# A graph transformer with a top-2 expert layer: experts' addresses from one weight tile, one block without a barrier, and the second normalisation at another place of ScalarE's step

## The chip, the cores and the metric

The kernel runs on one core of a Trainium2 chip. The metric is device time of one execution in microseconds (us). Three runs of the kernel before are known, and one further execution was profiled; the rows below come from that one. The engines are TensorE (PE for its matmuls, PEld for its weight loads, and a q behind either, as in PEldq, for what its sequencer itself executes), VectorE (DVE), ScalarE (ACT), GpSimd (POOL) and the queue of SyncE (SPq), which here only issues DMA transfers.

## What is computed

```python
x = x + gnn(layernorm(x), adj)        # x: 64 graphs of 128 nodes, 128 features, float32
x = x + ffn(layernorm(x))

def gnn(h, adj):                      # two attention layers of 4 heads under the mask adj > 0
    h0 = mha(h, Wq0, Wk0, Wv0)
    h1 = mha(concat(h, h0), Wq1, Wk1, Wv1)
    return relu(concat(h, h0, h1) @ Wout + bout)

def ffn(x):                           # 8 experts of width 256, the two best of each node, unweighted
    _, idx = top_k(x @ Wg + bg, 2)
    mask = one_hot(idx, 8).sum(axis=-2)
    h = gelu(einsum('td,edh->teh', x, W1) + b1)
    y = einsum('teh,ehd->ted', h, W2) + b2
    return einsum('ted,te->td', y, mask)
```

## The kernel before

**Graph part.** 64 graphs are worked off as 32 units of two. Each unit passes through pieces of work (`rows_x`, `qkv0`, `scores0`, `probs0`, `sums0`, the same with 1, `output`), and every engine has a table that says in which order it does these pieces in a step, and how many steps each unit lags behind: `ORDER` for TensorE, `ACT_ORDER`, `DVE_ORDER`, `POOL_ORDER`, `SP_ORDER`. An engine works its table off in order; semaphores join the engines. Pieces in `PAIRED` are done for four graphs together (a group j, of 16), so only every second step, and the program repeats itself every two steps. The text calls two steps a pair.

**From the attention to the experts.** For a group, DVE leaves mean and variance `mv` (L836) of the sum of input and attention output. POOL's `root2` works out `root` and `shift` from them (L505 to L514). ACT's `high2` normalises the rows to `xn` (L680, four instructions) and copies them to float16 in `pay` (L684); POOL's `low2` puts the remainder beside it (L525). Then SyncE issues four transposing transfers `x2T<-pay` (L379), and TensorE's `gate` multiplies them with the gate weights (L294, `bX<-wg_hi,x2T`) in the second step of the pair. DVE takes the two best experts, which name one of 28 classes (pairs of experts). TensorE's `ranks` counts the members of each class, ACT copies the counts to `rk` (L691), and POOL's `book` (L540 to L564, here under the name "ranks" in `POOL_ORDER`) gives every row a slot. In the next step `scatter` (L578) writes the four graphs' rows to `slots` in device memory with four indirect transfers. `book` works on a group that is one behind that of `low2` in the same step.

**Expert part.** After a barrier of all engines, a second block begins. Every 128 slots are a tile of rows with one pair of experts; there are 91. SyncE reads the tiles' pairs (`tab<-slots`, L1123), then for each tile issues a transposing transfer `xrT<-slots` (L1129), and for every fourth also `rows<-slots` (L1135). TensorE's `first(i)` does 12 matmuls of 128 x 128 x 128 (L294, `bQ`, `bV` or `bO` `<-xrT,w_hi` or `w_lo`), ACT four gelus (L1161), DVE splits the result into a high and a low part (L1176, L1178), TensorE's `second(i)` does 2 matmuls for the bias (L1225) and 12 for the output (L1238), DVE adds the rows (L1189), and POOL scatters the tile to `out` (L1145). `second(i)` stands two tiles behind `first(i)`. Which expert's weights a matmul reads is decided at run time: a register of TensorE's queue holds four tiles' pairs (L1096, loaded every fourth tile), and between the matmuls instructions of its sequencer shift, mask and add to make addresses.

Of the kernel before, what the change touches and what calls it, by code (L numbers as in the profile page):

```python
# [18 lines left out]
AX = mybir.AxisListType  # L19

P = 128
# [13 lines left out]
PAIRED = ("gate", "ranks", "root2", "high2", "low2", "slots", "scatter")  # L35
# [3 lines left out]
ACT_ORDER = (("rows_x", 0), ("scores1", 2), ("qkv0", 0), ("probs1", 2), ("rows_h0", 1), ("scores0", 0), ("ranks", 5),  # L39
             ("high2", 3), ("qkv1", 1), ("rows_h1", 2), ("probs0", 0))  # L40
DVE_ORDER = (("qkv1", 2), ("rows_h1", 3), ("probs0", 1), ("scores1", 2), ("rows_x", 0), ("output", 3),
             ("sums0", 1), ("qkv0", 0), ("probs1", 2), ("slots", 6), ("gate", 4), ("scores0", 0), ("rows_h0", 1), ("sums1", 2))
POOL_ORDER = (("rows_x", -1), ("root2", 3), ("low2", 3), ("ranks", 5), ("scatter", 6))
# [25 lines left out]
def gnn_moe_kernel(nc, x, adj, Wq0, bq0, Wk0, bk0, Wv0, bv0, Wq1, bq1, Wk1, bk1, Wv1, bv1,  # L69
# [33 lines left out]
    with ExitStack() as ctx:  # L103
# [12 lines left out]
        brows = sb("brows", [6 + NB1, P])  # L116
        bcols = sb("bcols", [P, 6 + NB1])
        bq = [bcols[:, 0:1], bcols[:, 1:2]]
# [15 lines left out]
        staged = sb("staged", [P, 2 * E * HID])  # L134
        w1_f = staged[:, 0:E * HID].rearrange("p (e h) -> p e h", e=E)
        w2_f = staged[:, E * HID:2 * E * HID].rearrange("p (e c d) -> p e c d", e=E, c=NC)
        b1_pair = sb("b1_pair", [P, E, E, 2 * NC])
        b2_part = [sb(f"b2_part{k}", [B2_ROWS, E, D], BF16) for k in range(2)]
        b2_rest = sb("b2_rest", [B2_ROWS, E, D])
        b2_rows = sb("b2_rows", [P, E, D], BF16)  # L140
        w1_hi = sb("w1_hi", [P, E, HID], F16)
        w1_lo = sb("w1_lo", [P, E, HID], BF16)
        w2_hi = sb("w2_hi", [P, E, NC, D], F16)
        w2_lo = sb("w2_lo", [P, E, NC, D], BF16)
# [28 lines left out]
        ab = sb("ab", [P, G, 2])  # L173
# [22 lines left out]
        gnn = ctx.enter_context(ExitStack())  # L196

        def ring(depth, name, shape, dt=F32):
            return [gnn.enter_context(nc.sbuf_tensor(f"{name}_{r}", shape, dt)) for r in range(depth)] * (RING // depth)
# [56 lines left out]
        norm_step, root_set, last_paid = sem("norm_step"), sem("root_set"), sem("last_paid")  # L256
# [7 lines left out]

        def n(filled, u):
            return uses(filled, u, UNITS)

# [67 lines left out]
        with nc.Block() as block:  # L335
# [48 lines left out]

            @block.gpsimd
            def _(pool):
# [20 lines left out]
                def constants():  # L407
# [7 lines left out]
                    for k in range(PAYS):  # L415
                        nc.gpsimd.memset(pay[k][:, :, EXPERT + 1:ROW], 0)
# [23 lines left out]

                def pair_biases():

                    nc.gpsimd.tensor_copy(b1_pair[:, :, :, 0:NC], bcols[:, 6:6 + NB1].rearrange("p (a c) -> p a c", c=NC)
                                          .unsqueeze(2).broadcast_to([P, E, E, NC]))
                    nc.gpsimd.tensor_copy(b1_pair[:, :, :, NC:2 * NC],
                                          bcols[:, 6:6 + NB1].rearrange("p (b c) -> p b c", c=NC)
                                          .unsqueeze(1).broadcast_to([P, E, E, NC])).then_inc(low_weights, 1)
# [40 lines left out]
                norm_steps, member_steps, book_steps = [0], [0], [0]  # L488
# [11 lines left out]
                def root_again(u, r):  # L500
# [16 lines left out]
                    if j >= 1:  # L517
                        pool.wait_ge(code_set, j)
                        nc.gpsimd.tensor_copy(pay[(j - 1) % PAYS][:, :, EXPERT], code[(j - 1) % 2][:, :])
# [8 lines left out]
                def book(u, r):  # L528
# [7 lines left out]
                    first, new = PAD + 1, scan[1][:, PAD:PAD + CLASSES]  # L536
                    pool.wait_ge(empty[BANK["ranks"]], n("ranks", u) + 1)
# [28 lines left out]
                def scatter(u, r):  # L566
                    j = u // 2
                    if j == GROUPS - 1:
                        pool.wait_ge(code_set, j + 1)
                        nc.gpsimd.tensor_copy(pay[j % PAYS][:, :, EXPERT], code[j % 2][:, :]).then_inc(last_paid, 1)  # L570
                        pool.wait_ge(last_paid, 1)
# [335 lines left out]
            def _(pe):  # L907
# [172 lines left out]
                })  # L1080

        gnn.close()

        LOADS, HIDDEN = 4, 4
# [30 lines left out]
        with nc.Block() as block:  # L1117
# [48 lines left out]
            def _(dve):  # L1166
# [25 lines left out]
                for i in range(TILES + BEHIND):  # L1192
                    if i < TILES:
                        split(i)
# [73 lines left out]
```

## Time and profile before

| | us |
|---|---|
| median of three runs | 873.25 |
| lowest and highest run | 872.61, 873.3 |
| the profiled execution | 871.58 |
| its span, first to last instruction | 869.8 |
| mean granted TensorE clock | 0.891 of full speed |

Busy shares over the span: PE 75%, PEld 57%, DVE 64%, ACT 54%, POOL 48%. The span has three parts: the graph part up to about 577 us (the last scatter to `slots` starts at 576.80), a gap in which TensorE has next to nothing to do, and the expert part from 587.3 us on. A time of the page or of an answer counts from the span's start.

### The profile page before, as it was taken

Reading aid. Unit: us, or ns where it says so; the run is one execution under the profiler, and the core shown is the slowest. Engines: PE = TensorE matmul, PEld = TensorE weight load, DVE = VectorE, ACT = ScalarE, POOL = GpSimd, SP = SyncE. Lnnn points to the kernel's source line nnn. Section 1 sums busy time; section 2 is a strip of 40 time slices with the busy share of each in tenths; the row PEclk is TensorE's granted clock in tenths of the full one; section 3 lists DMA queues with packets and bytes.
Section 4 is the critical chain, followed back from the end, with each engine's and each line's share of the span. In section 5 each row is a group of like instructions: output and inputs, shape, how many; then the busy total and the mean of one; then the engine's idle time right before and its main releaser. Section 6 shows DMA issues by size and latency. Waiting matters only on the chain. (4 is left out here: it accounts for less than half of the span.)

```text
span 869.8 us, 24743 instructions
## 1 busy us (share of the span) xinstructions
PE 649.3 (75%) x8271; PEld 497.3 (57%) x8271; DVE 553.6 (64%) x1603; ACT 466.4 (54%) x1413; POOL 419.8 (48%) x862
## 2 busy tenths in 40 slices
PE   2887778778778778778787875008888888888884
PEld 1675557566657657666666664006666566666562
DVE  5798778878878778788787685104444444444442
ACT  4686667568567567657766763104333334334331
POOL 3317276675574575475476446642333333333332
PEclk8898779889899899979989897558999999999997
DMA  8977011110111110110110011103322223222210
GB/s 228 285 256 226 10 45 21 39 46 20 40 45 20 40 47 19 39 52 15 39 52 16 25 40 39 37 31 83 73 67 68 62 70 71 69 67 57 44 42 1
DMA packets 95447, 55.34 MB, mean 64 GB/s; under 512 B 49226, under 2 KB 91629, under 8 KB 95330
## 3 DMA queue, kind: packets, MB, share of 16 engines
q1 hardware_dynamic: 77138, 27.76, 13.9%
q0 software_dynamic: 5984, 13.13, 4.6%
q10 hardware_dynamic: 12208, 12.87, 4.5%
q8 instruction: 75, 1.23, 0.6%
q14 instruction: 42, 0.34, 0.1%
HBM read 17.78 MB, written 27.55 MB: 52 GB/s over the span
## 5 line engine op out<-in xcount | busy, mean ns | idle before, releaser
L661 ACT ACTIVATE pr<-bS,nmax 128x128 f32<-128x128 f32 x512 | 138.9, 382 | 111.6 <-DVE nmax L791 111.5
L1145 POOL DMA_INDIRECT out<-ysum,rows x91 | 89.9, 988 | 193.1 <-DVE ysum L1189 190.2
L1176 DVE CAST hg_hi<-hg 128x512 f16<-128x512 f32 x91 | 45.0, 494 | 141.4 <-ACT hg L1161 129.7
L791 DVE TENSOR_REDUCE nmax<-bS 128x4 f32<-128x512 f32 x128 | 82.1, 683 | 9.0 <-PE bS L973 8.4
L1002 PE MATMUL bT<-ident,pr 128*128 128x128 f32 x512 | 75.5, 294 | 4.0 <-ACT pr L661 4.0
L578 POOL DMA_INDIRECT slots<-pay,slot x64 | 64.4, 1007 | 21.2 <-issue 18.7
L1002 PEld LDWEIGHTS bT<-ident,pr 128*128 128x128 f32 x512 | 64.0, 155 | 6.2 <-ACT pr L661 6.2
L1178 DVE TENSOR_TENSOR hg_lo<-hg,hg_hi 128x512 f16<-128x512 f32 x91 | 63.0, 692 | 3.1
L1161 ACT ACTIVATE hg<-bQ,b_pair 128x128 f32<-128x128 f32 x124 | 35.3, 368 | 54.5 <-PE bQ L294 54.5
L1161 ACT ACTIVATE hg<-bV,b_pair 128x128 f32<-128x128 f32 x120 | 34.3, 369 | 53.2 <-PE bV L294 53.2
L1161 ACT ACTIVATE hg<-bO,b_pair 128x128 f32<-128x128 f32 x120 | 34.2, 368 | 53.2 <-PE bO L294 52.8
L294 PE MATMUL bQ<-xrT,w_hi 128*128 128x128 f16 x248 | 33.2, 226 | 37.6 <-DMA xrT<-slots 25.6
L973 PE MATMUL bS<-k1T,q1T 32*128 32x128 f16 x768 | 35.9, 217 | 28.1 <-ACT k1T L649 17.8
L525 POOL TENSOR_TENSOR pay<-xn,pay 128x512 f16<-128x512 f32 x16 | 18.4, 1153 | 75.2 <-ACT pay L684 75.2
L779 DVE SCALAR_TENSOR_TENSOR q1T<-bO,bcols,q1T 128x256 f16<-128x256 f32 x32 | 15.4, 482 | 60.8 <-ACT q1T L649 60.8
L973 PEld LDWEIGHTS bS<-k1T,q1T 32*128 32x128 f16 x768 | 23.7, 93 | 50.1 <-ACT q1T L649 24.8
L944 PE MATMUL bO<-h0T,wa_hi 128*128 128x256 f16 x32 | 10.2, 318 | 54.0 <-DVE h0T L772 54.0
L505 POOL TENSOR_SCALAR ve<-mv 128x4 f32<-128x4 f32 x16 | 3.7, 233 | 89.2 <-DVE mv L836 89.2
L758 DVE TENSOR_TENSOR pr0T_lo<-bT,pr0T_hi 128x512 f16<-128x512 f32 x64 | 41.5, 683 | 6.0 <-ACT pr0T_hi L629 5.7
L294 PE MATMUL bV<-wa_hi,xT 128*128 128x128 f16 x256 | 44.5, 248 | 0.0
L294 PEld LDWEIGHTS bQ<-xrT,w_hi 128*128 x248 | 14.3, 98 | 50.8 <-issue 46.3
L294 PE MATMUL bV<-xrT,w_hi 128*128 128x128 f16 x240 | 32.2, 226 | 13.1 <-ACT hg L1161 6.8
(258 smaller groups left out, 2493.1 us busy)
## 6 DMA issues: line engine op xcount, KB each, us to landing
slots<-blank ACTq DMA_DIRECT2D x5, 1496.0 KB, 6.2
rows<-slots SPq DMA_DIRECT2D x22, 264.0 KB
slots<-blank ACTq DMA_DIRECT2D x3, 1632.0 KB, 10.9
adj<-in_adj SPq DMA_DIRECT2D x32, 128.0 KB, 2.2
xs<-in_x SPq DMA_DIRECT2D x7, 512.0 KB, 7.3
xrT<-slots SPq DMA_TRANSPOSE x91, 2.6
out<-ysum,rows POOLq DMA_INDIRECT x91, 2.3
staged<-in_L_ffn_W SPq DMA_DIRECT2D x1, 1024.0 KB
```

Source lines behind the costliest of these rows:

```text
L294: last = nc.tensor.matmul(dst, a, b, start=(m == 0), stop=(m == len(terms) - 1))
L525: nc.gpsimd.tensor_tensor(pay_part(k, 1), xn2[:, :, :], pay_part(k, 0), ALU.subtract).then_inc(lo2_set, 1)
L578: nc.gpsimd.indirect_dma_start(slots[:, :], bass.IndirectOffsetOnAxis(slot[j % 2][:, b:b + 1], 0), pay[j % PAYS][:, b, :], None).then_inc( ...
L661: last = nc.scalar.activation(pr[l][r][:, j, a, :], bS[j][:, a * T:(a + 1) * T], ACT.Exp, bias=nmax[l][r][:, j, a:a + 1])
L758: nc.vector.tensor_tensor(prT_lo[l][r][:, j, :, :].rearrange("p a b -> p (a b)"), bT[j][:, :], prT_hi[l][r][:, j, :, :].rearrange("p a b - ...
L791: nc.vector.tensor_reduce(nmax[l][r][:, j, :], bS[j][:, :].rearrange("p (a k) -> p a k", k=T), axis=AX.X, op=ALU.max, negate=True).then_in ...
L973: last = nc.tensor.matmul(bS[j][:, a * T:(a + 1) * T], qT[l][r][hs, qh, ts], kT[l][r][hs, kh, ts], start=False, stop=(qh, kh) == (1, 0) an ...
L1002: last = nc.tensor.transpose(bT[j][:, a * T:(a + 1) * T], pr[l][r][:, j, a, :], ident[:, :])
L1145: nc.gpsimd.indirect_dma_start(flat, bass.IndirectOffsetOnAxis(rows[i // SET % SETS][:, i % SET, D:D + 1].bitcast(U32), 0), ysum[k][:, :], ...
L1161: last = nc.scalar.activation(hg[i % 2][:, c, :], bH[i % 3][:, c * SLOTS:(c + 1) * SLOTS], ACT.Gelu, bias=b1_codes[:, bass.ds(k, 1), c:c + ...
L1176: nc.vector.tensor_copy(hg_hi[i % HIDDEN][:, :, :], hg[i % 2][:, :, :]).then_inc(H_hi, 1)
L1178: nc.vector.tensor_tensor(hg_lo[i % HIDDEN][:, :, :].rearrange("p c t -> p (c t)"), hg[i % 2][:, :, :].rearrange("p c t -> p (c t)"), hg_h ...
```

## The change

Three things change together.

1. **Addresses.** The four weight tensors and the second bias of all experts lie in one tile of bytes, `experts`, so an expert's number times one constant gives every address. The numbers of the two experts are kept as two bytes for a tile, and eight of them are loaded as eight registers every fourth tile, without a bounds check. All addresses of `first(i)` or `second(i)` are worked out together by `to_reg`, ahead of the semaphore waits of that piece. ACT does the same for its biases and reads them from `bcols`; the table `b1_pair` and POOL's `pair_biases` are dropped.
2. **One block.** The expert part follows in the same block, without a barrier. Its tiles lie in the memory of `staged`, which the graph part has used up early. SyncE waits for the scatters and then issues `tab`.
3. **Order.** ACT's `high2` is cut in two: the four normalising instructions are a piece `norm2` between `rows_h0` and `scores0`, ahead of `ranks`; the copy to float16 stays `high2` and stands after `rows_h1`. On POOL, `book` stands ahead of `low2`, and begins with the copy of the experts' numbers into `pay`, which stood in `root2` (L519) and, for the last group, in `scatter`.

```diff
-PAIRED = ("gate", "ranks", "root2", "high2", "low2", "slots", "scatter")
+PAIRED = ("gate", "ranks", "root2", "norm2", "high2", "low2", "slots", "book", "scatter")
-ACT_ORDER = (("rows_x", 0), ("scores1", 2), ("qkv0", 0), ("probs1", 2), ("rows_h0", 1), ("scores0", 0), ("ranks", 5),
-             ("high2", 3), ("qkv1", 1), ("rows_h1", 2), ("probs0", 0))
+ACT_ORDER = (("rows_x", 0), ("scores1", 2), ("qkv0", 0), ("probs1", 2), ("rows_h0", 1), ("norm2", 3), ("scores0", 0),
+             ("ranks", 5), ("qkv1", 1), ("rows_h1", 2), ("high2", 3), ("probs0", 0))
-POOL_ORDER = (("rows_x", -1), ("root2", 3), ("low2", 3), ("ranks", 5), ("scatter", 6))
+POOL_ORDER = (("rows_x", -1), ("root2", 3), ("book", 5), ("low2", 3), ("scatter", 6))
...
-        b1_pair = sb("b1_pair", [P, E, E, 2 * NC])
-        w1_hi = sb("w1_hi", [P, E, HID], F16)
-        w1_lo = sb("w1_lo", [P, E, HID], BF16)
-        w2_hi = sb("w2_hi", [P, E, NC, D], F16)
-        w2_lo = sb("w2_lo", [P, E, NC, D], BF16)
+        ROWS_AT, EXPERT_BYTES = 8 * HID, 8 * HID + 2 * D
+        experts_at = -(-nc.sbuf_base // 32) * 32
+        experts = sb("experts", [P, E, EXPERT_BYTES], U8)
+        w1_hi, w1_lo, w2_hi, w2_lo = [experts[:, :, k * 2 * HID:(k + 1) * 2 * HID].bitcast(dt)
+                                      for k, dt in enumerate((F16, BF16, F16, BF16))]
...
+        def numbers(eng, held, i):
+            if i % PACK == 0:
+                at = packed[0:1, i:i + PACK, :].rearrange("p a b -> p (a b)")
+                _, held["loaded"] = nc.values_load_multi_w_load_instructions(
+                    at, engines=[eng], min_val=0, max_val=E - 1,
+                    skip_runtime_bounds_check_because="numbers of experts, or zero, as this program wrote them")
+            return held["loaded"][2 * (i % PACK):2 * (i % PACK) + 2]
+        def expert_part(e, k, c, dt):
+            return experts_flat[:, bass.ds(e * EXPERT_BYTES + k * 2 * HID + c * 2 * P, 2 * P)].bitcast(dt)
...
-                    if j >= 1:
-                        pool.wait_ge(code_set, j)
-                        nc.gpsimd.tensor_copy(pay[(j - 1) % PAYS][:, :, EXPERT], code[(j - 1) % 2][:, :])
...
+                    pool.wait_ge(code_set, j + 1)
+                    nc.gpsimd.tensor_copy(pay[j % PAYS][:, :, EXPERT:EXPERT + 2], ab[j % 2][:, :, :])
                     pool.wait_ge(empty[BANK["ranks"]], n("ranks", u) + 1)
...
-        with nc.Block() as block:
...
 # first(i) on TensorE
-                    word, at = word_of(pe, held, i), 8 * (i % 4)
-                    chosen[i] = [pe.snap((word >> k) & 7, min_val=0, max_val=E - 1) for k in (at + 3, at)]
+                    chosen[i] = numbers(ENGINE.PE, held, i)
+                    for e in chosen[i]:
+                        for k, c in W1:
+                            pe.to_reg(e * EXPERT_BYTES + experts_at + k * 2 * HID + c * 2 * P + 2 * (P - 1))
                     pe.wait_ge(xr_in[i % LOADS], 16 * (i // LOADS + 1))
...
 # second(i) on TensorE
+                    for e in chosen[i]:
+                        pe.to_reg(e * EXPERT_BYTES + experts_at + ROWS_AT)
+                        for k, c in W2:
+                            pe.to_reg(e * EXPERT_BYTES + experts_at + k * 2 * HID + c * 2 * P)
                     pe.wait_ge(H_lo, i + 1)
```

**The order on ScalarE.** The rows are a step in which a group is normalised, from `h0T` to `xT`. `pr_0` are the exps of `scores0`, `rk` the counts, `xn` the normalised rows, `pay<-xn` the copy to float16. Before:

```order
L642 ACTIVATE h0T<-bQ,bcols 128x256
L661 ACTIVATE pr_0<-bS,nmax_0 128x128 x8
L691 ACTIVATE rk<-bX 128x140
L680 ACTIVATE xn<-pay,shift,root 128x128 x4
L684 ACTIVATE pay<-xn 128x4x128
L649 ACTIVATE q1T<-bO,bcols 128x256
L649 ACTIVATE k1T<-bQ,bcols 128x256
L652 ACTIVATE v_hi<-bV 128x8x32
L642 ACTIVATE h1T<-bX,bcols 128x256
L629 ACTIVATE pr0T_hi<-bT 128x512 x2
L637 ACTIVATE xT<-bV 128x256
```

Now:

```order
L708 ACTIVATE h0T<-bQ,bcols 128x256
L746 ACTIVATE xn<-pay,shift,root 128x128 x4
L727 ACTIVATE pr_0<-bS,nmax_0 128x128 x8
L760 ACTIVATE rk<-bX 128x140
L715 ACTIVATE q1T<-bO,bcols 128x256
L715 ACTIVATE k1T<-bQ,bcols 128x256
L718 ACTIVATE v_hi<-bV 128x8x32
L708 ACTIVATE h1T<-bX,bcols 128x256
L753 ACTIVATE pay<-xn 128x4x128
L695 ACTIVATE pr0T_hi<-bT 128x512 x2
L703 ACTIVATE xT<-bV 128x256
```

The normalisation has moved up past the exps and the counts, and the copy down past four other instructions.

**The order on GpSimd.** The rows run from the end of `root2` (`shift`) to what stands behind it; `book` is the series from `scan<-scan` to `end_at`, of which only the first rows are shown. Before:

```order
L514 TENSOR_SCALAR shift<-shift 128x4
L515 IOTA pay 128x4
L519 CAST pay<-code 128x4
L525 TENSOR_TENSOR pay<-xn,pay 128x4x128
L540 COPY scan<-scan 128x1
L541 TENSOR_TENSOR fits<-room,rk 128x112
L542 TENSOR_TENSOR need<-rk,room 128x28
```

Now, at `shift` and, further down, at the end of `book`:

```order
L575 TENSOR_SCALAR shift<-shift 128x4
L576 IOTA pay 128x4
L596 CAST pay<-ab 128x4x2
L600 COPY scan<-scan 128x1
L601 TENSOR_TENSOR fits<-room,rk 128x112
L602 TENSOR_TENSOR need<-rk,room 128x28
...
L624 TENSOR_TENSOR end_at<-end_at,lift 128x28
L583 TENSOR_TENSOR pay<-xn,pay 128x4x128
L634 DMA slots<-pay,slot 11648x272 x4
```

`low2` (`pay<-xn,pay`), which stood directly behind `root2`, now stands behind the whole of `book`.

**The order on TensorE.** The rows are one `second` of the expert part, or its first half; REGISTER_ALU and ISA are instructions of the sequencer, and `L1225`/`L1240` are the bias matmuls. Before:

```order
L1225 ISA
L1225 MATMUL bX<-b_rows,ones_t 128x128
L1225 ISA
L1225 MATMUL bX<-b_rows,ones_t 128x128
L1238 REGISTER_ALU
L1238 MATMUL bX<-w_hi,hg_hi 128x128
L1238 REGISTER_ALU
L1238 MATMUL bX<-w_lo,hg_hi 128x128
L1238 MATMUL bX<-w_hi,hg_lo 128x128
L1238 REGISTER_ALU
L1238 MATMUL bX<-w_hi,hg_hi 128x128
```

Now, a whole `second` and the whole `first` that follows it:

```order
L1232 ISA
L1234 ISA
L1240 MATMUL bS<-experts,ones_t 128x128 x2
L1249 MATMUL bS<-experts,staged 128x128 x12
L1218 ISA x2
L345 MATMUL bO<-staged,experts 128x128 x12
```

Where an instruction of the sequencer stood before most matmuls, the 26 matmuls of a tile now stand in two unbroken runs with two ISA rows ahead of each.

## Rows read from the trace of the kernel before

**Rows 1.** Expert part, every scatter to `out`: duration in ns min/median/max; first and last start

```profile
L1145 POOL DMA_INDIRECT out<-ysum,rows x91: 982/982/1047, 596.3 to 859.7; - x91
```

**Rows 2.** Busy time by stretch: length, PE, PEld, DVE, ACT, POOL, clock, DMA share, GB/s

```profile
300.00:400.00 100.00, 80.54 (x1181) 64.99 (x1180) 78.51 (x238) 67.54 (x202) 58.62 (x140) 0.90 0.12 35
620.00:700.00 80.00, 68.27 (x702) 48.11 (x700) 37.34 (x81) 30.53 (x109) 26.66 (x28) 1.00 0.30 69
321.00:324.30 3.30, 3.30 (x24) 3.04 (x23) 1.53 (x4) 2.46 (x8) 2.88 (x4) 0.51 0.35 128
```

**Rows 3.** Sequencer instructions of TensorE in the expert part, by line

```profile
L294 PEldq ALU_OP  x705: 32/36/47, 587.0 to 853.2; - x177
L1238 PEldq ALU_OP  x728: 32/32/32, 592.9 to 857.2; - x182
L1096 PEldq TENSOR_LOAD <-packed x23: 297/301/508, 586.1 to 845.6; - x23
```

**Rows 4.** Timeline of PE: start, duration, instruction; graph part, then expert part

```profile
303.90 0.22 PE L294 MATMUL bV<-wa_hi,xT 128*128 128x128 f16 x1
304.51 0.22 PE L294 MATMUL bV<-wa_hi,h0T 128*128 128x128 f16 x1
...
724.77 0.22 PE L294 MATMUL bO<-xrT,w_lo 128*128 128x128 f16 x1
725.08 0.28 PE L294 MATMUL bO<-xrT,w_hi 128*128 128x128 f16 x2
...
726.81 0.22 PE L1238 MATMUL bX<-w_hi,hg_lo 128*128 x1
727.83 0.28 PE L294 MATMUL bQ<-xrT,w_hi 128*128 128x128 f16 x2 [0.80 <-ACT hg L1161]
```

**Rows 5.** Timeline of SyncE's queue at the start of the expert part

```profile
586.30 5.05 SPq L1129 DMA_TRANSPOSE xrT<-slots  x4
```

**Rows 6.** Timeline of one pair, end of `root2` to the gate, in [] idle before

```profile
332.80 0.24 POOL L514 TENSOR_SCALAR shift<-shift 128x4 f32<-128x4 f32 x1
333.66 2.17 ACT L661 ACTIVATE pr<-bS,nmax 128x128 f32<-128x128 f32 x8 [1.78 <-DVE nmax L791]
335.67 0.34 ACT L691 ACTIVATE rk<-bX 128x140 f32<-128x140 f32 x1
335.84 1.69 ACT L680 ACTIVATE xn<-pay,shift,root 128x128 f32<-128x128 f32 x4
338.28 1.15 POOL L525 TENSOR_TENSOR pay<-xn,pay 128x512 f16<-128x512 f32 x1 [4.98 <-ACT pay L684]
339.46 6.30 SPq L379 DMA_TRANSPOSE x2T<-pay  x4
347.07 0.61 POOL L478 TENSOR_TENSOR xn<-xs,rstd 128x256 f32<-128x256 f32 x1
347.63 0.18 PE L294 MATMUL bX<-wg_hi,x2T 128*128 128x8 f16 x1
348.23 0.18 DVE L850 TENSOR_TENSOR gs<-bX,bg_bc 128x32 f32<-128x32 f32 x1
```

**Rows 7.** All transfers that write `x2T`, durations in ns, and issue to landing

```profile
L379 SPq DMA_TRANSPOSE x2T<-pay x64: 1168/1247/3056, 74.0 to 555.2; - x64
...
DMA to landing us min/median/max: 2.3/2.9/9.0
```

**Rows 8.** Timeline of the last group, and the start of the expert part

```profile
561.73 0.29 ACT L691 ACTIVATE rk<-bX 128x140 f32<-128x140 f32 x1 [11.60 <-PE bX L1060]
564.55 0.20 POOL L540 COPY scan<-scan 128x1 f32<-128x1 f32 x1
576.80 0.96 POOL L578 DMA_INDIRECT slots<-pay,slot  x1 [0.30 <-issue]
583.44 0.94 SPq L1123 DMA_DIRECT2D tab<-slots  x1
587.32 0.39 PE L294 MATMUL bQ<-xrT,w_hi 128*128 128x128 f16 x2 [25.63 <-DMA xrT<-slots]
```

## What the change will do to the time

> **What bounds the kernel now.** I read the busy times by stretch first, then the timeline of one pair of steps and of one tile, then the sequencer's own instructions.
>
> The expert part lasts from the first to the last scatter of a tile, 596.3 to 859.7 for 91 tiles [rows 1]: 263.4/90 = 2.93 us for a tile. In 620 to 700 no engine but TensorE is near its limit: those 80 us hold 27 tiles, so DVE is busy 37.34/27 = 1.38 us for each, ACT 30.53/27 = 1.13, POOL about 1 [rows 2]. TensorE shows 68 of 80 us at full clock, but its busy time is modelled from long overlapping matmuls, so I look at starts. A tile has 26 matmuls. In the graph part twelve of the same size start between 303.90 and 304.51, (304.51 - 303.90)/11 = 0.0555 us apart [rows 4]; 26 x 0.0555 = 1.44 us is all that the array needs. The other 1.49 us are the sequencer's. It executes 705 + 728 = 1433 additions and shifts, 15.7 for a tile, of 32 to 36 ns each, and a load of 301 ns every fourth tile [rows 3], and the array runs dry behind them: where three sequencer instructions stand between two matmuls, those start at 724.77 and 725.08, 0.31 us apart. So the expert part is bound by TensorE's sequencer.
>
> The graph part repeats every two steps, at some 31.6 us. PE is busy 80.5 of 100 us, DVE 78.5, ACT 67.5, POOL 58.6 [rows 2]: none is full, and what sets the time is a circle of waits. The part of it that the change touches is in [rows 6]: `root2` ends on POOL at 332.80 + 0.24 = 333.04; ACT does the exps (333.66), `rk` (335.67) and the normalisation (335.84, 1.69 us); POOL's `low2` runs 338.28 to 339.43; the four transposing transfers are issued over 339.46 to 345.76; the gate starts on PE at 347.63, and DVE takes its result at 348.23. The last transfer is issued at 345.76 - 1.25 = 344.51 and with the shortest landing of 2.3 us [rows 7] is in at 346.8. So the gate has a slack of some 0.8 us; 1.0 is what I take for the mean over the groups. It is small.
>
> **The change part by part.**
>
> *Addresses.* The additions between the matmuls go. Ahead of each of the two runs there are now two sequencer instructions that make all addresses, and one more for the semaphore where a piece waits for two things: three, as between 724.77 and 725.08. I price each transition at that 0.31 us. A tile is then 11 x 0.0555 + 0.31 + 13 x 0.0555 + 0.31 = 0.61 + 0.72 + 0.62 = 1.95 us. The load comes on top. Before, the matmuls around a load, an unpacking, an assertion, a wait and three address instructions stand 727.83 - 726.81 = 1.02 us apart [rows 4], 0.71 more than 0.31; of that the unpacking and the assertion go, and I keep 0.45, or 0.11 for a tile: 2.06. What seven more registers in one load cost no row shows. Below it is nothing; above, each is a load of its own, 7 x 0.301 / 4 = 0.53 us for a tile. They come by one instruction from eight neighbouring bytes, which is nearer to the low end; I take 0.04. A tile comes to 2.10 us, and the expert part falls by 90 x (2.93 - 2.10) = 75 us. The other engines fit below: DVE 1.38, ACT 1.13 and its own address work, SyncE 5.05 us for the transposing transfers of four tiles, 1.26 for one, and a shorter transfer every fourth tile [rows 5].
>
> The Trainium skill ("Runtime: NRT & Kernel Launch", Instruction fetch mechanics) states that a register load costs about 200 ns a register, even in bulk. By it the seven would cost 7 x 0.2 / 4 = 0.35 us for a tile, an estimate from that page, and the sum would be 28 us higher. The single load of 301 ns here neither confirms nor excludes it.
>
> *Order.* This is the other large term. The exps wait for DVE until 333.66, so `norm2`, started at 333.07, takes that idle time and ends at 334.7; the exps (335.67 - 333.66 = 2.01) end at 336.7, `rk` (0.34) at 337.1, which is 4.06 after `root2`'s end. Only then can `book` start, since it reads `rk`. It lasts from 339.43 to the next instruction of POOL at 347.07, 7.64 us. `low2` (1.15) ended 6.39 after `root2` before and now ends 4.06 + 7.64 + 1.15 = 12.85 after it, 6.4 us later; the copy to float16 is done by then, being behind four short instructions. Queued behind `low2` are the transfers, then the gate on PE; behind the gate on PE stand `ranks`, `sums1` and `qkv1`, and on DVE the choice of experts, the maxima of `scores0` and `h0T`, which PE needs for `qkv1`. DVE has no backlog there: it takes the gate's result 0.6 us after PE starts it. So PE and DVE both stand still, and what follows keeps its pace: 6.4 - 1.0 = 5.4 us for a pair. 13 groups (1 to 13) pay it, 70 us; group 0, in the ramp, 0.8. What is gained inside (`q1T` about a microsecond earlier) lies ahead of the stalled gate and gives nothing.
>
> *The last groups and the barrier.* Groups 14 and 15 have no slack: PE stands waiting already, and before the last `rk` even ACT is idle for 11.60 us [rows 8]. Each pays its whole shift, 6.4 and a little, since their neighbours on ACT are late too; I take 7.05 for each, so the last `rk` comes at 561.73 + 14.1 and ends at 576.1 on this clock. `book` follows at once, where before it started at 564.55, 2.5 us after `rk`, behind the scatters [rows 8]. From its start to the last scatter are 576.80 - 564.55 = 12.25 us, less 0.65 for the dropped copy: 587.7. The rows land 2.4 later (as `x2T`'s do, 2.3 to 2.9, [rows 7]) and `tab` is issued at 590.2, with no barrier between; before at 583.44, which is 6.64 after the last scatter's start. That is 6.75 later. From `tab` to the first matmul, 587.32 - 583.44 = 3.9 us, stays. The dropped `pair_biases` and the copies lie in idle time of POOL.
>
> **Sum.** On the profiled execution, 871.58: 871.58 + 70.2 + 0.8 + 6.75 - 75 = 874.3, so 874 us. The median of the runs, 873.25, is 1.7 above that execution, within what I can't resolve; a run differs from no change by more than about 0.2% when it is below 871.5 or above 875. Two terms of 70 and 75 us cancel. That is not a forecast of no effect: the two halves of the trace will both be far from before.
>
> **Rivals.**
>
> *The registers are dear.* The load costs a fixed price for each register. Between the bounds above, half of the upper one (0.26 us for a tile, 0.22 more than in the sum) gives 874 + 20 = 894; all of it 874 + 44 = 918. For it: one register takes 301 ns, ten times an addition. Against: nothing in the rows. With `book`'s stall it decides for slower from 0.01 us for a tile upward. The skill's rule named above gives 902 by the page's figure. Chance 0.24; slower.
>
> *The gate doesn't stall.* If `book` were done earlier, or the chain ran along another engine, the 70 us go, `tab` comes 4 us earlier instead of later, and `q1T`'s gain of up to 0.7 us for a pair appears: 871.6 - 75 - 4 - 9 = 783; half a stall gives 829. For it: PE idles 20 of 100 us, so there is room in principle. Against: the 0.8 us of slack, and a shift of 6.4 computed from rows of the same pair. Chance 0.16; faster.
>
> **How the numbers follow.** The forecast case has 0.43, and its own range is 858 to 888 (the stall 4.6 to 6.0 a pair, a tile 2.0 to 2.2). It lies across the bounds: 0.17 faster, 0.07 same, 0.19 slower. Faster: 0.17 + 0.16 + 0.12 = 0.45; slower: 0.19 + 0.24 + 0.05 = 0.48; same 0.07. The range for eight in ten is 815 to 910: it leaves out the full form of "the gate doesn't stall" and the upper end of the dear registers.
>
> **What would show it.** Right: scatters to `out` about 2.1 us apart; on TensorE runs of 12 and 14 matmuls at 0.055 us with gaps of about 0.3 us between; a load every fourth tile of about 0.3 to 0.5 us; in the graph part a pair of 37 us, PE idle some 5 to 6 us ahead of the gate with the transfers `x2T<-pay` as releaser, `low2` directly behind `book` and 12.9 us after `root2`. Wrong: a load of over 1 us; gaps of 0.1 us between runs; a gate that starts without a wait; a pair that stays at 31.6 us.

## The result: 3.2% faster, and what the profile after shows

The median of the changed kernel is 844.95 us (844.28 to 845.24), against 873.27 us of the kernel before, run beside it; the ratio is 0.9676, with a 95% interval of 0.966 to 0.9693. The forecast was 874 us, about no change. The time lies within the wide range of the forecast (815 to 910) and below that of the forecast case (858 to 888). Its profiled execution took 844.88 us, with a span of 842.9 us, 26.9 less than before.

First the busy time by stretch, for the kernel after: a stretch of the graph part, and one of the expert part (length; PE, PEld, DVE, ACT, POOL; clock, DMA share, GB/s).

```profile
300.00:400.00 100.00, 66.51 (x940) 52.36 (x938) 67.32 (x207) 53.88 (x160) 51.64 (x112) 0.80 0.12 34
680.00:760.00 80.00, 65.61 (x1147) 64.02 (x1145) 59.37 (x133) 50.32 (x177) 47.42 (x43) 1.00 0.50 111
```

Beside [rows 2], the graph part does less in the same 100 us: PE starts 940 matmuls instead of 1181, and every engine is less busy. The expert part does more: 1147 matmuls in 80 us instead of 702. PE's busy time there has hardly moved (68.3 before, 65.6 now); the counts tell the speed, as the modelled busy time does not.

**The graph part.** The timeline of one pair after, from the end of `root2` to the gate, the same place as [rows 6]:

```profile
367.52 0.24 POOL L575 TENSOR_SCALAR shift<-shift 128x4 f32<-128x4 f32 x1
367.80 1.65 ACT L746 ACTIVATE xn<-pay,shift,root 128x128 f32<-128x128 f32 x4 [1.18 <-POOL shift L575]
369.35 2.14 ACT L727 ACTIVATE pr<-bS,nmax 128x128 f32<-128x128 f32 x8
371.35 0.32 ACT L760 ACTIVATE rk<-bX 128x140 f32<-128x140 f32 x1
371.73 0.18 POOL L600 COPY scan<-scan 128x1 f32<-128x1 f32 x1 [3.71 <-ACT rk L760]
372.85 0.70 ACT L753 ACTIVATE pay<-xn 128x512 f16<-128x512 f32 x1
379.43 1.16 POOL L583 TENSOR_TENSOR pay<-xn,pay 128x512 f16<-128x512 f32 x1
380.61 5.04 SPq L430 DMA_TRANSPOSE x2T<-pay  x4
387.36 0.19 PE L345 MATMUL bX<-wg_hi,x2T 128*128 128x8 f16 x1 [5.66 <-DMA x2T<-pay]
387.89 0.19 DVE L935 TENSOR_TENSOR gs<-bX,bg_bc 128x32 f32<-128x32 f32 x1 [5.54 <-PE bX L345]
```

`book` begins at 371.73, when `rk` is there, and `low2` starts at 379.43 although its input was ready at 373.55 (372.85 + 0.70). It ends 12.83 us after `root2`'s end (380.59 - 367.76), and PE waits 5.66 us for the transfers, DVE 5.54 for PE. The next `root2` ends 37.49 later. The gate of group 13 starts at 574.57 instead of 507.44, 67.1 us later, and the first gate of the last group at 638.81 instead of 557.58, that is 81.2 us later.

**The expert part.** Scatters to `out` and the loads of the experts' numbers, to be read beside [rows 1] and [rows 3] (duration in ns min/median/max; first and last start):

```profile
L647 POOL DMA_INDIRECT out<-ysum,rows x91: 982/1127/1349, 670.1 to 832.5; - x91
```

```profile
L300 PEldq TENSOR_LOAD <-packed x23: 1917/1997/2111, 660.2 to 820.3; - x23
```

(832.5 - 670.1)/90 = 1.80 us for a tile, 1.12 less than before. That mean is of two kinds of tile, as the timeline of PE shows:

```profile
716.89 0.83 PE L345 MATMUL bQ<-staged,experts 128*128 128x128 f16 x12
717.56 0.27 PE L1240 MATMUL bT<-experts,ones_t 128*128 x2
717.67 0.83 PE L1249 MATMUL bT<-experts,staged 128*128 x12
718.34 0.83 PE L345 MATMUL bV<-staged,experts 128*128 128x128 f16 x12
...
719.12 0.83 PE L1249 MATMUL bT<-experts,staged 128*128 x12
721.20 0.83 PE L345 MATMUL bO<-staged,experts 128*128 128x128 f16 x12 [1.24 <-ACT staged L793]
```

From 716.89 to 718.34 are 1.45 us: 26 matmuls at 0.0558, with no gap at all between the runs. Ahead of every fourth tile comes a load, and the next run starts 2.08 us after the last began (721.20 - 719.12) instead of 0.67. The profile names ACT as what ended the idle time. But ACT's gelus were done at 720.36, while TensorE's own load, which began at 718.8, lasted until 720.8:

```profile
719.21 1.15 ACT L793 ACTIVATE staged<-bV,bcols 128x128 f32<-128x128 f32 x4 [0.31 <-PE bV L345]
```

```profile
L300 PEldq TENSOR_LOAD <-packed x1: 1968/1968/1968, 718.8 to 718.8; - x1
```

Behind the load stand two address instructions and a wait, the last of which begins at 721.1. So the wait comes from TensorE's load and not from the one that ScalarE makes of the same numbers.

**The seam.** Timeline after, to be read beside [rows 8]:

```profile
654.95 0.96 POOL L634 DMA_INDIRECT slots<-pay,slot  x1 [0.30 <-issue]
657.47 0.94 SPq L438 DMA_DIRECT2D tab<-slots  x1
```

```profile
662.66 0.61 PE L345 MATMUL bQ<-staged,experts 128*128 128x128 f16 x4 [20.37 <-issue]
```

`tab` is issued 2.52 us after the last scatter's start instead of 6.64. From `tab` to the first matmul are 5.2 us instead of 3.9, since the first numbers take a load of 2 us too; with the shorter loads of `pack1` below it is 3.9 again (658.22 to 662.12).

The span's 26.9 us less are so made up: gate of the last group +81.2; from there to `tab` 18.7 instead of 25.9, -7.2; to the first matmul +1.3; from the first to the last scatter to `out` 162.4 instead of 263.4, -101.0; what is left, -1.2, is ahead of the first of these scatters and behind the last.

### The profile page after: what moved, and what is told of

The parts are those of the page before. It is cut to its first block and busy times, and to the rows that moved or that the text cites. A ratio compares the mean times of both kernels' runs of the same rounds, so it can differ in the third digit from the quotient of the medians.

```text
span 842.9 us, 22698 instructions
## 1 busy us (share of the span) xinstructions
PE 558.2 (66%) x8271; PEld 461.9 (55%) x8271; DVE 556.0 (66%) x1603; ACT 465.1 (55%) x1413; POOL 430.8 (51%) x860
## 5 line engine op out<-in xcount | busy, mean ns | idle before, releaser
L647 POOL DMA_INDIRECT out<-ysum,rows x91 | 100.4, 1103 | 77.2 <-DVE ysum L1015 54.8
L345 PE MATMUL bX<-wg_hi,x2T 128*128 128x8 f16 x128 | 7.7, 170 | 105.6 <-DMA x2T<-pay 103.1
L1002 DVE CAST staged<-staged 128x512 f16<-128x512 f32 x91 | 42.7, 469 | 43.5 <-ACT staged L793 39.2
L1004 DVE TENSOR_TENSOR staged<-staged 128x512 f16<-128x512 f32 x91 | 63.0, 692 | 3.1
L793 ACT ACTIVATE staged<-bQ,bcols 128x128 f32<-128x128 f32 x124 | 35.5, 369 | 19.9 <-PE bQ L345 18.1
L345 PE MATMUL bQ<-staged,experts 128*128 128x128 f16 x372 | 26.4, 222 | 29.4 <-issue 20.4
L793 ACT ACTIVATE staged<-bV,bcols 128x128 f32<-128x128 f32 x120 | 34.3, 368 | 20.6 <-PE bV L345 20.4
L793 ACT ACTIVATE staged<-bO,bcols 128x128 f32<-128x128 f32 x120 | 34.3, 369 | 19.3 <-PE bO L345 17.2
L843 DVE TENSOR_TENSOR pr1T_lo<-bT,pr1T_hi 128x512 f16<-128x512 f32 x64 | 41.1, 681 | 0.8 <-ACT pr1T_hi L695 0.8
L695 ACT ACTIVATE pr0T_hi<-bT 128x512 f16<-128x512 f32 x64 | 37.3, 637 | 7.4 <-PE bT L1120 7.1
L1062 PE MATMUL bO<-h0T,wa_hi 128*128 128x256 f16 x32 | 10.6, 332 | 46.3 <-DVE h0T L857 46.3
```

The costliest lines, as they stand in the source:

```text
L345: last = nc.tensor.matmul(dst, a, b, start=(m == 0), stop=(m == len(terms) - 1))
L647: nc.gpsimd.indirect_dma_start(flat, bass.IndirectOffsetOnAxis(rows[i // SET % SETS][:, i % SET, D:D + 1].bitcast(U32), 0), ysum[k][:, :], ...
L695: nc.scalar.activation(prT_hi[l][r][:, j, :, :].rearrange("p a b -> p (a b)"), bT[j][:, :], ACT.Copy).then_inc(T_hi[j], 1)
L793: last = nc.scalar.activation(hg[i % 2][:, q, :], bH[i % 3][:, q * SLOTS:(q + 1) * SLOTS], ACT.Gelu, bias=bcols_b[:, bass.ds(at + 4 * (6 + ...
L843: nc.vector.tensor_tensor(prT_lo[l][r][:, j, :, :].rearrange("p a b -> p (a b)"), bT[j][:, :], prT_hi[l][r][:, j, :, :].rearrange("p a b - ...
L1002: nc.vector.tensor_copy(hg_hi[i % HIDDEN][:, :, :], hg[i % 2][:, :, :]).then_inc(H_hi, 1)
```

## The experiments

Each ran beside the kernel before, whose median was 872.5 to 873.8 us there, and on the same chip as it; a ratio has its 95% interval. Differences to the changed kernel, and between experiments that did not run together, are between medians of different sessions, so a microsecond of them is not resolved. The edits are to the changed kernel, and in orders_pack2, orders_pack1_l6, word2 and norm_first_pack1 to orders_pack1; before_book_first edits the kernel before.

**book_last.** Is the stall the order on GpSimd?

```diff
-POOL_ORDER = (("rows_x", -1), ("root2", 3), ("book", 5), ("low2", 3), ("scatter", 6))
+POOL_ORDER = (("rows_x", -1), ("root2", 3), ("low2", 3), ("book", 5), ("scatter", 6))
```

> The changed kernel with low2 ahead of book on GpSimd again; ScalarE's new order stays. Theory A (the 5.6 us that TensorE waits at every gate come from low2 standing behind book): low2 ends at most 1 us later after root2 than in the kernel before, the gate waits less than 0.5 us, a pair of steps is 31.6 to 32 us instead of 37.5, and the time falls by 13 to 15 times 5.7 us, to 760 to 770 us. Theory B (the wait comes from ScalarE's new order, the copy to float16 behind four other instructions): the gate still waits 4 us or more, and the time stays above 820 us. Theory C (the lower TensorE clock makes the graph part long, and the wait is only where it shows): the time stays above 820 us too, with a clock at the same level.

771.52 us, ratio 0.8828 (0.8814 to 0.8843): 73.4 us less than the changed kernel. The gate in its trace:

```profile
340.05 1.15 POOL L583 TENSOR_TENSOR pay<-xn,pay 128x512 f16<-128x512 f32 x1 [5.77 <-ACT pay L753]
348.17 0.10 PEld L345 LDWEIGHTS bX<-wg_hi,x2T 128*128 128x128 f16 x1 [0.28 <-DMA x2T<-pay]
```

The wait of 5.7 us is 0.28. `low2` ends 7.03 us after `root2`, where it was 12.83 (and 6.39 in the kernel before). Theory A's mechanism holds, though the time is 1.5 us above its range; one line of a table costs about what the prediction had the whole change of addresses earn. In 300 to 400 the granted clock is 0.90 again, as before, so theory C, in which the lower clock makes the graph part long, falls too.

**act_before.** The reverse: the old order on ScalarE, `book` still first.

```diff
-ACT_ORDER = (("rows_x", 0), ("scores1", 2), ("qkv0", 0), ("probs1", 2), ("rows_h0", 1), ("norm2", 3), ("scores0", 0),
-             ("ranks", 5), ("qkv1", 1), ("rows_h1", 2), ("high2", 3), ("probs0", 0))
+ACT_ORDER = (("rows_x", 0), ("scores1", 2), ("qkv0", 0), ("probs1", 2), ("rows_h0", 1), ("scores0", 0), ("ranks", 5),
+             ("norm2", 3), ("high2", 3), ("qkv1", 1), ("rows_h1", 2), ("probs0", 0))
```

> The changed kernel with ScalarE's old order (normalisation and copy together behind the counts); book stays ahead of low2. Theory A: the counts reach book 1.1 us earlier after root2, so low2 ends 1.1 us earlier and a pair is about 36.4 us; the time is about 830 us (14 times 1.1 less). Theory B (ScalarE's order is the cause): the wait at the gate goes, time 760 to 775 us. If the early normalisation were worth something with book first, this run would be slower than 845 us.

830.26 us, ratio 0.9507 (0.9491 to 0.9523), 14.7 less. The gate still waits:

```profile
365.19 0.34 ACT L760 ACTIVATE rk<-bX 128x140 f32<-128x140 f32 x1
365.59 0.18 POOL L600 COPY scan<-scan 128x1 f32<-128x1 f32 x1 [2.77 <-ACT rk L760]
381.03 0.10 PEld L345 LDWEIGHTS bX<-wg_hi,x2T 128*128 128x128 f16 x1 [4.03 <-DMA x2T<-pay]
```

It is what theory A has. With `book` ahead of `low2`, the early normalisation holds up the counts and costs: `book` starts 3.0 us after `root2` here (365.59, and `root2` ends at 362.56), 4.0 in the changed kernel.

**before_book_first.** The one edit to the kernel before.

```diff
-POOL_ORDER = (("rows_x", -1), ("root2", 3), ("low2", 3), ("ranks", 5), ("scatter", 6))
+POOL_ORDER = (("rows_x", -1), ("root2", 3), ("ranks", 5), ("low2", 3), ("scatter", 6))
```

> The kernel before with one edit: on GpSimd book stands ahead of low2. ScalarE's order, the expert part and the barrier are those of before. Theory A (the order of these two alone makes the stall, 4 to 4.5 us a pair with ScalarE's old order, whose counts come 1.1 us earlier): the gate waits about 3.8 us in each pair, and the time is 873 plus about 65, 930 to 942 us. Theory B (the stall needs the rest of the change, as ScalarE's late copy or the long queue of a single block): below 890 us.

934.28 us, ratio 1.0703 (1.0662 to 1.0744): 61.2 us slower than before, by the same wait. In 300 to 400 of its trace:

```profile
PE bX L294 <- DMA x2T<-pay: 10.6, 3, 3.9
```

Three gates wait 10.6 us together, the longest 3.9. The order makes the stall alone, with the old expert part and the barrier.

**pack1.** How much of a load does TensorE feel?

```diff
-        PACK = 4
+        PACK = 1
```

> The changed kernel with the two experts' numbers of one tile loaded for each tile, instead of eight numbers every fourth. Theory A (a register costs about 0.25 us, and the sequencer is up to about 0.9 us ahead of the array, so a load shorter than that is hidden): a load takes about 0.5 to 0.55 us, all tiles come 1.45 us apart instead of 1.81 on average, time about 813 us. Theory B (a load stops the array for its own length, however long): a tile is 1.45 + 0.5 us, time about 858 us. Theory C (a load has a large fixed part, and eight in one is the saving): loads of over 1 us, time above 870 us.

828.45 us, ratio 0.9485 (0.947 to 0.9501), 16.5 less than the changed kernel: the direction of theory A, half its size. The loads and the scatters in its trace:

```profile
L300 PEldq TENSOR_LOAD <-packed x91: 517/522/717, 661.1 to 808.0; - x91
```

```profile
L647 POOL DMA_INDIRECT out<-ysum,rows x91: 982/1123/1435, 670.0 to 816.2; - x91
```

Two registers take 0.52 us, and tiles of the timeline are at best 1.45 us apart, with a load in each, as these two:

```profile
737.72 0.83 PE L345 MATMUL bV<-staged,experts 128*128 128x128 f16 x12
...
739.17 0.83 PE L345 MATMUL bO<-staged,experts 128*128 128x128 f16 x12
```

So a load of that length is hidden. But the mean is 146.2/90 = 1.62 us, and what PE waits for in 680 to 800 is new:

```profile
PE bV L345 <- DMA staged<-slots: 2.3, 3, 1.9
PE bO L345 <- DMA staged<-slots: 2.2, 5, 1.1
```

The transposed rows come late now and then, by up to 1.9 us. With SyncE at 1.26 us a transfer and more [rows 5] that is plausible, and not shown.

**strewn.** The addresses made where they are used, still from one weight tile.

```diff
-                    for e in chosen[i]:
-                        for k, c in W1:
-                            pe.to_reg(e * EXPERT_BYTES + experts_at + k * 2 * HID + c * 2 * P + 2 * (P - 1))
...
-                        pe.to_reg(e * EXPERT_BYTES + experts_at + ROWS_AT)
-                        for k, c in W2:
-                            pe.to_reg(e * EXPERT_BYTES + experts_at + k * 2 * HID + c * 2 * P)
```

> The changed kernel without the calls that work out TensorE's addresses together: each address is made where its matmul stands, so additions stand between the matmuls again, on the one weight tile. Theory A (what counts is that the runs of matmuls are unbroken, so that the sequencer gets ahead of the array and hides additions, waits and part of the load): a tile without a load takes 2.4 to 2.8 us, one with a load 2 us more, on average about 3.0, and the time is 930 to 970 us. Theory B (the gain comes from having fewer or cheaper address instructions by the one tile of weights, wherever they stand): about 2.0 us for a tile and 850 to 880 us.

938.04 us, ratio 1.0742 (1.072 to 1.0763): 93 us slower than the changed kernel and within the range of theory A. Its sequencer's instructions, the tiles, and three pieces of the timeline:

```profile
L1242 PEldq ALU_OP  x728: 32/32/32, 666.3 to 921.5; - x182
L345 PEldq ALU_OP  x546: 32/32/42, 662.1 to 917.5; - x182
L345 PEldq FUSED_REGOPS  x182: 37/37/42, 662.0 to 917.2; - x182
L1233 PEldq ALU_OP  x182: 32/32/32, 665.9 to 920.5; - x182
```

```profile
L647 POOL DMA_INDIRECT out<-ysum,rows x91: 982/982/1463, 669.5 to 923.7; - x91
```

```profile
719.97 1.13 PE L345 MATMUL bQ<-staged,experts 128*128 128x128 f16 x12
720.94 0.28 PE L1233 MATMUL bT<-experts,ones_t 128*128 x2
721.05 1.01 PE L1242 MATMUL bT<-experts,staged 128*128 x12
722.00 1.08 PE L345 MATMUL bV<-staged,experts 128*128 128x128 f16 x12
```

A tile takes 254.2/90 = 2.82 us. A quarter of the tiles carry a load of 1.97 us that nothing covers, some 0.5 us on the mean, so one without a load takes about 2.3 (2.03 here from 719.97 to 722.00, and 2.34 from there to the next). There are 18 address instructions for a tile (1638/91) and two waits: 2.3/20 = 0.115 us for each. The trace has this pitch directly. These are the eight additions of one `second`, with twelve matmuls between and behind them:

```profile
L1242 PEldq ALU_OP  x8: 32/32/32, 714.0 to 714.8; - x8
```

(714.8 - 714.0)/7 = 0.114 us from one to the next, whether one matmul stands between them or two. The same figure fits the kernel before: 15.7 additions [rows 3], 6 fused instructions and two waits are 23.7, times 0.115 2.73 us, where a tile took 2.93 with its load. And in the changed kernel 4 fused instructions and two waits are 0.7 us, less than the array's 1.45, so they cost nothing.

Two things limit what this run shows. Its clock is lower in the expert part, where the kernels before and after have 1.00:

```profile
680.00:900.00 220.00, 179.82 (x1988) 155.79 (x1987) 102.78 (x232) 87.71 (x308) 78.43 (x78) 0.86 0.28 66
717.23:719.97 2.74, 2.74 (x26) 2.74 (x27) 0.07 (x1) 1.14 (x4) 0.98 (x1) 0.50 0.07 21
```

A tile wholly at the lower level (0.50) took 2.74 us, the one at full clock from 722.00 on 2.34. So some of the 93 us is the clock; 0.28 of the time at the lower level, times 0.4 us, times 90 tiles is about 10 us, an estimate. And the edit changes the number of address instructions (18 instead of 4) together with their place; no run changes the place alone.

**orders_pack1.** Both old orders and short loads; `ACT_ORDER` is that of act_before.

```diff
-        PACK = 4
+        PACK = 1
-POOL_ORDER = (("rows_x", -1), ("root2", 3), ("book", 5), ("low2", 3), ("scatter", 6))
+POOL_ORDER = (("rows_x", -1), ("root2", 3), ("low2", 3), ("book", 5), ("scatter", 6))
```

> The changed kernel with both old orders (low2 ahead of book, ScalarE's normalisation and copy behind the counts) and with two numbers loaded for each tile. If the two effects found before add up (about 73 us for the order, 16.5 us for the shorter loads), the time is about 755 us. If ScalarE's old order is worth something on its own, as the kernel with book last waits at the gate for 0.1 to 0.7 us, it is some 5 to 8 us less, near 750. If the transfers bind once the graph part is short, it is above 760.

751.02 us, ratio 0.8596 (0.8573 to 0.8619). The two effects add up to 755 (844.95 - 73.4 - 16.5), and the rest is ScalarE's old order, which book_last didn't have: the last group's gate is at 558.95 here and at 562.16 there. With `low2` first, the order of the change on ScalarE costs some 3 us.

**orders_pack2.** As that, with `PACK = 2`.

> As orders_pack1, with four numbers loaded every second tile. A register costs about 0.25 us, so a load takes about 1.0 us. Theory A (17 matmuls, 0.93 us, wait in TensorE's queue and cover a load of that length): the two tiles together take 2.9 to 3.2 us, and the time is within 10 us of orders_pack1. Theory B (only loads up to about half of that are covered): 3.4 us for two tiles, 20 us or more above orders_pack1.

758.51 us, ratio 0.8692 (0.8678 to 0.8707), 7.5 more. Loads, and four tiles of its timeline:

```profile
L300 PEldq TENSOR_LOAD <-packed x46: 984/1054/1197, 584.8 to 739.0; - x46
```

```profile
660.43 0.83 PE L345 MATMUL bV<-staged,experts 128*128 128x128 f16 x12
...
662.31 0.83 PE L345 MATMUL bO<-staged,experts 128*128 128x128 f16 x12 [0.26 <-issue]
...
663.76 0.83 PE L345 MATMUL bQ<-staged,experts 128*128 128x128 f16 x12
...
665.72 0.83 PE L345 MATMUL bV<-staged,experts 128*128 128x128 f16 x12 [0.35 <-issue]
```

Tiles of 1.88 to 1.96 us stand between tiles of 1.45. A load of 1.05 us shows as about 0.45, one of 2.0 as 1.4, one of 0.52 not at all: the array has work for about 0.6 us (an estimate from these differences) beyond what the address instructions behind the load use up. Neither theory had it: the pair takes 3.4 us as in B, but against 1.63 for each tile of orders_pack1 that is only 7.5 us.

**orders_pack1_l6.** Six buffers for the transposed rows.

```diff
-        LOADS, HIDDEN, SET, SETS, BEHIND = 4, 4, 4, 3, 2
+        LOADS, HIDDEN, SET, SETS, BEHIND = 6, 4, 4, 3, 2
```

> As orders_pack1, with six buffers for the transposed rows instead of four, so that SyncE's transfers can be issued earlier. Theory A (what is left above 1.45 us for a tile, 0.17 us, is late transfers): 1.47 to 1.55 us for a tile, 7 to 14 us less. Theory B (it is the sequencer, filled by the loads): no change beyond 2 us.

751.43 us, ratio 0.8616 (0.8602 to 0.863), the same as orders_pack1. Issuing earlier doesn't help. Nor is it the sequencer alone, since PE still waits for `staged<-slots` in this trace (7.8 us in 600 to 720); the queue of SyncE takes 6 to 7 us for the transfers of four tiles where TensorE would take 5.8:

```profile
602.19 5.83 SPq L444 DMA_TRANSPOSE staged<-slots  x4
...
608.69 6.64 SPq L444 DMA_TRANSPOSE staged<-slots  x4
```

Part of those 6 us is waiting for TensorE, so that the transfers' own rate binds is likely, and not shown.

**word2.** One register of 32 bits for two tiles, shifted and masked ahead of the run.

```diff
+            if i % 2 == 0:
+                held["word"] = e.value_load(words[0:1, i // 2:i // 2 + 1], min_val=0, max_val=0x07070707)
+            return [e.snap((held["word"] >> s) & 7, min_val=0, max_val=E - 1) for s in (16 * (i % 2), 16 * (i % 2) + 8)]
```

> As orders_pack1, but one register of 32 bits is loaded every second tile, and shifted and masked into the experts' numbers, all ahead of the run of matmuls. Theory A (each instruction of the sequencer that is no matmul takes it about 0.11 us, matmuls next to nothing, and a tile takes the longer of that sum and 1.45 us): 4 address, about 4 shift and 2 wait instructions and half a load with its unpacking and assertion are 1.1 + 0.3 = 1.4 to 1.5 us, so 1.5 to 1.7 us for a tile and 745 to 760 us. Theory B (shifts and masks are dear wherever they stand): a tile over 2 us, and the time above 785 us.

755.19 us, ratio 0.8654 (0.8629 to 0.8679), within theory A's range, and 4.2 us above orders_pack1. The profiles put 2.3 us of that into the expert part (1.66 us a tile instead of 1.63); the rest is in the graph part, which the edit leaves alone. Nothing is gained by one register for two tiles: a load of 0.31 us, shorter than the 0.52 that was hidden, is followed by unpacking, an assertion, shifts and masks, and behind them PE waits again (0.27 us ahead of 667.07).

**two_blocks.** The expert part in a block of its own again, after a barrier.

```diff
+        with nc.Block() as block:
```

The expert part of each engine stands under that line, unchanged.

> The changed kernel with its expert part in a block of its own again, after a barrier; nothing else is changed. The prediction's term: tab is issued about 6.6 us after the last scatter's start instead of 2.5, so 4.1 us later, time 849 us. Rival: the barrier lies beside the landing of the scatters, or the load of the first numbers, and nothing changes beyond 1 us.

849.39 us, ratio 0.9732 (0.9716 to 0.9749), 4.4 more than the changed kernel. In its trace:

```profile
656.65 0.96 POOL L616 DMA_INDIRECT slots<-pay,slot  x1 [0.30 <-issue]
663.29 0.94 SPq L1135 DMA_DIRECT2D tab<-slots  x1
```

6.64 us, to the digit of before, and 4.1 more than without the barrier. Its price is as predicted.

**norm_first_pack1.** As orders_pack1, with the normalisation and the copy both ahead of the exps.

```diff
+ACT_ORDER = (("rows_x", 0), ("scores1", 2), ("qkv0", 0), ("probs1", 2), ("rows_h0", 1), ("norm2", 3), ("high2", 3),
+             ("scores0", 0), ("ranks", 5), ("qkv1", 1), ("rows_h1", 2), ("probs0", 0))
```

> As orders_pack1, with ScalarE's normalisation and copy together ahead of the exps of scores0, so that low2, directly behind root2, can start earlier. Theory A (the gate isn't what the graph part waits for once low2 is first): nothing to gain; the exps and the counts come up to 1.3 us later, time 751 to 765 us. Theory B (an earlier normalisation shortens the pair): 735 to 745 us.

738.74 us, ratio 0.8462 (0.8436 to 0.8489): the fastest of all, 12.3 us below orders_pack1. I had put theory A first, and it fell. What ScalarE waits for in 300 to 400, in orders_pack1 and here:

```profile
ACT pr L727 <- DVE nmax L876: 22.0, 10, 4.6
```

```profile
ACT pr L727 <- DVE nmax L876: 14.4, 3, 4.8
```

The normalisation runs while ScalarE would wait for the maxima, and that idle time shrinks by 7.6 us in three pairs; `low2` ends 3.58 us after `root2` instead of 6.38. A pair is about 0.9 us shorter (the gates of groups 1 and 13 are 377.05 us apart instead of 387.94, twelve pairs). That what stands behind the counts (`q1T` and on) comes earlier is the likely way from the one to the other, and not shown. It is a gain like the "up to 0.7 us for a pair" that the prediction set aside. But the change didn't have it in reach: it moved the normalisation up and the copy down, and so `low2`, which needs the copy, ends 7.03 us after `root2` in book_last, later than in the old order. The early normalisation pays only with the copy directly behind it, and with `low2` first.

## Why the prediction was wrong

**The stall at the gate: right.** 12.83 us from `root2` to the end of `low2` where 12.85 was worked out, waits of 5.66 where 5.4 was; the last group's gate 81.2 us later, where 70.2 + 0.8 + 14.1 = 85.1 was. The last two groups pay 14.1 as worked out; groups 1 to 13 pay 65.8 (67.1 less the 1.3 of group 0) instead of 70.2. book_last, act_before and before_book_first show the cause from three sides. The rival "the gate doesn't stall" is out.

**The seam: right.** 7.2 us less from the last gate to `tab`, where 6.75 - 14.1 = -7.35 was worked out; two_blocks confirms the barrier's part. Only the first load, +1.3, was missing.

**The addresses: the step that failed.** "I price each transition at that 0.31 us" took the time between two matmuls with three sequencer instructions between them, 724.77 to 725.08, as a cost added to the array's time. It isn't added. The sequencer and the array work side by side, and a tile takes the longer of the two: in the kernel before the sequencer was the longer throughout (23.7 instructions at 0.115 us), so it never got ahead and every one of its instructions showed as a gap. With 6 it gets ahead, and none shows. How far ahead is limited, as the next term shows. The two transitions were priced at 0.62 us a tile; measured, the runs stand at 0.67 us from start to start, which is no gap at all. The evidence I gave against the rival "the sequencer runs ahead", that additions cost time even behind three unbroken matmuls, is just what a sequencer that is the bound looks like. The Trainium skill ("TensorE: Matmul & The Clock Gate", Back-to-back issue gap) speaks of a 64-deep window through which weight loads and matmuls are pipelined. It says nothing of other instructions of the sequencer, so it speaks for that rival only in part. The pitch that it gives for such a stream of weights and matmuls of 128 columns, some 81 ns, isn't that of this trace, 0.0558 us.

**The load: mis-sized.** "They come by one instruction from eight neighbouring bytes, which is nearer to the low end; I take 0.04." The load takes 2.0 us for eight registers, 1.05 for four, 0.52 for two and 0.30 for one: about 0.25 us a register. The Trainium skill ("Runtime: NRT & Kernel Launch", Instruction fetch mechanics) states some 200 ns a register, even in bulk, in a passage on the loads that the runtime injects; the trace agrees in kind and is a quarter higher. The rival "the registers are dear" was right in its mechanism. Of the load's 2.0 us the array felt 1.4, 0.35 for a tile, where 0.11 + 0.04 = 0.15 was forecast. It felt that much although over four tiles the sequencer has less to do than the array: 24 instructions at 0.115 and 2.0 are 4.8 us, four times 1.45 are 5.8, and the four took 7.2. So "the longer of the two" holds for work that is spread out. A single stretch of sequencer work that is longer than its lead, about 0.6 us here, shows all the same.

Two errors of opposite sign met in one term. A tile was forecast at 2.10 us: 0.61 + 0.72 for the runs, 0.62 for transitions, 0.15 for the load. It is 1.45 + 0.35 = 1.80. So the expert part gave 101 us and not 75, and those 26 us are most of the 29 between the forecast and the result. That the time still lies within the wide range is in part luck: one error took back 0.2 of the 0.5 us a tile of the other, and neither rival alone would have given this time. Both rivals held at once, and I had costed each only alone.

**The clock: a rival that stays small.** In the graph part the mean clock fell from 0.90 to 0.80 while PE idled longer, and it is 0.90 again in book_last, where PE doesn't. But the 81.2 us over 15 gates are 5.4 each, no more than the wait.

## What to carry to other kernels

Before adding a sequencer's instruction to an array's time, find out which of the two is the bound: a gap behind each instruction means that the sequencer is, and then its instructions have to be counted over a whole tile, and those taken away are worth their full price until the array's own time is reached. Loads of registers are priced by the register, and short ones spread over the tiles are hidden where one long one is not, since the sequencer's lead is short. When two pieces share an in-order engine, put first the one whose output starts the longer chain: here 7.7 us of bookkeeping that nothing in the step waited for stood ahead of 1.2 us that the gate waited for, and cost 73 us.

## What was not expected of the hardware

A register load scales with its registers (0.30, 0.52, 1.05 and 2.0 us for one, two, four and eight) although their bytes lie side by side. TensorE's matmuls cost its sequencer so little that 26 of them and six other instructions fit in 1.45 us, while an address instruction between them takes some 0.115 us of it (0.114 from start to start in strewn), three times the 32 to 37 ns that the profile gives as its duration. And a register load hides only as far as the sequencer's lead reaches, about 0.6 us here, though the sequencer has time to spare over four tiles.
